# Low parts of the probabilities on GpSimd, and the turns of slice weights and tokens by DMA, in a vision tower layer

### Which function is being tuned?

```python
h = einsum("bnk,ek->bne", patches(x), W) + b                 # 441 tokens of 256 per image
# layer 1: attention over the 32 nearest neighbours
z = layernorm(h)
d2 = x2[:, :, None] + x2[:, None, :] - 2 * z @ z.T           # diagonal raised
adj = top_k(-d2, 32)
q, k, v = split(z @ Wqkv)                                    # 8 heads of 64
attn = softmax(where(adj, q @ k.T * SCALE, -inf))
h = h + (attn @ v) @ Wout + bout
# layer 2: attention over 64 slices per head
z2 = layernorm(h)
fx = z2 @ W_fx + b_fx
sw = softmax(((z2 @ W_x + b_x) @ W_slice + b_slice) / clip(temperature, 0.1, 5.0))
token = (sw.T @ fx) / (sum(sw) + 1e-5)                       # 64 tokens per head
out_slice = softmax(token @ W_q @ (token @ W_k).T * SCALE) @ (token @ W_v)
h = h + (sw @ out_slice) @ W_out + b_out
```

### What does the change do?

GpSimd scales the probabilities in place by the reciprocal sums and subtracts the high part (VectorE did both in one operation for the low part, ScalarE scaled for the high one). ScalarE converts the scaled values. For the normed tokens of images 1 to 3 in the first layer, and of all images in the second, ScalarE and GpSimd take the parts before the turn, and a DMA turns them; the slice weights are turned by DMA straight from their parts. The outputs add up in h2, and the tile res is gone. Small operations of the norms and of the slice softmax move from VectorE to GpSimd. The instruction lists of all engines are in a new order. The number of probability buffers becomes a constant, with the value two.

```diff
...
+PROBS = 2
...
+            def turn_z_parts(use, g, dst):
+
+                sp.wait_ge(z_part_low, 2 * use + g + 1)
+                take_wait()
+                for t in (2 * g, 2 * g + 1):
+                    sp.dma_start_transpose(dst[:, :, :, cols_of(t)].rearrange("p x c n -> p (x c) n"),
+                                           z_parts[:, t, :, :].rearrange("p x n -> p (x n)")).then_inc(z_turned[g], 16)
...
+            def turn_sw(i, t):
+
+                if i > 0 and t == 0:
+                    sp.wait_ge(*rest.holds("out", i - 1, NT - 1))
+                sp.wait_ge(sw_low, i * NT + t + 1)
+                take_wait()
+                if t < NT - 1:
+                    sp.dma_start_transpose(swT[:, :, :, cols_of(t)].rearrange("p x c k -> p (x c) k"),
+                                           sw_hl[:, t, :, :].rearrange("p x n -> p (x n)")).then_inc(swT_in, 16)
...
             def high_parts(i, s):
 
-                act.wait_ge(rec_ready, i * STEPS + s + 1)
...
-                    n = 2 * (s % 2) + j
-                    A_(parts[s % 2][:, 0, j * NP:j * NP + TOKENS], probs[s % 2][:, j, :], ACT.Copy, scale=rec[:, n:n + 1])\
-                        .then_inc(part_high, 1)
+                    act.wait_ge(scaled, i * TILES + 2 * s + j + 1)
+                    A_(parts[s % 2][:, 0, j * NP:j * NP + TOKENS], probs[probs_place(i, s)][:, j, :], ACT.Copy).then_inc(part_high, 1)
...
-            def low_parts(i, s):
-                for j in range(2):
-                    n = 2 * (s % 2) + j
-                    own = slice(j * NP, j * NP + TOKENS)
-                    dve.wait_ge(part_high, i * TILES + 2 * s + j + 1)
-                    V.scalar_tensor_tensor(out=parts[s % 2][:, 1, own], in0=probs[s % 2][:, j, :], scalar=rec[:, n:n + 1],
-                                           in1=parts[s % 2][:, 0, own], op0=ALU.mult, op1=ALU.subtract)\
-                     .then_inc(part_low, 1)
...
-            def low_z2(i, g):
-                dve.wait_ge(z2_high, 2 * i + g + 1)
-                low_part(two_tiles(z2T_of[i][1], g), rest.bank("z2T", i, g)[:, :].rearrange("p (c n) -> p c n", c=EC),
-                         two_tiles(z2T_of[i][0], g)).then_inc(rest.free_of("z2T"), 1)
...
+            def scale_probs(i, s):
+
+                pool.wait_ge(rec_ready, i * STEPS + s + 1)
+                for j in range(2):
+                    n = 2 * probs_place(i, s) + j
+                    G_.tensor_scalar(probs[probs_place(i, s)][:, j, :], probs[probs_place(i, s)][:, j, :], rec[:, n:n + 1], None, ALU.mult)\
+                      .then_inc(scaled, 1)
+
+            def low_parts(i, s):
+
+                pool.wait_ge(scaled, i * TILES + 2 * s + 2)
+                for j in range(2):
+                    own = slice(j * NP, j * NP + TOKENS)
+                    pool.wait_ge(part_high, i * TILES + 2 * s + j + 1)
+                    G_.tensor_tensor(parts[s % 2][:, 1, own], probs[probs_place(i, s)][:, j, :], parts[s % 2][:, 0, own], ALU.subtract)\
+                      .then_inc(part_low, 1)
+
+            def z_low_part(use, g):
+
+                pool.wait_ge(z_part_high, 2 * use + g + 1)
+                two = slice(2 * g, 2 * g + 2)
+                G_.tensor_tensor(z_parts[:, two, 1, :], zf[:, two, :], z_parts[:, two, 0, :], ALU.subtract)\
+                  .then_inc(z_part_low, 1)
...
```

More of the change, by code:

```diff
@@ L220, in build @@
         rstd1, x2row, nb1 = [sb(n, [P, NT]) for n in ("rstd1", "x2row", "nb1")]
-        off1, off2 = sb("off1", [P, 2, NT]), sb("off2", [P, 2, NT])
         zf = sb("zf", [P, NT, E])
-        zT_h, zT_l = [[sb(f"zT_{x}{b}", [P, EC, WIDE], fp16) for b in range(2)] for x in "hl"]
+        z_parts = sb("z_parts", [P, NT, 2, E], fp16)
+        zT = [sb(f"zT{b}", [P, 2, EC, WIDE], fp16) for b in range(2)]
+        zT_h, zT_l = [[x[:, n] for x in zT] for n in range(2)]
         x2 = sb("x2", [P, NP])
@@ L232, in build @@
         v_h, v_l = [sb(n, [P, NT, INNER], fp16) for n in ("v_h", "v_l")]
-        probs = [sb(f"probs{b}", [P, 2, TOKENS]) for b in range(2)]
+        probs = [sb(f"probs{b}", [P, 2, TOKENS]) for b in range(PROBS)]
         parts = [sb(f"parts{b}", [P, 2, 2 * NP], fp16) for b in range(2)]
-        nmx, den, rec = [sb(n, [P, 4]) for n in ("nmx", "den", "rec")]
+        nmx, den, rec = [sb(n, [P, 2 * PROBS]) for n in ("nmx", "den", "rec")]
         probsT = sb("probsT", [P, 2, 2, BLOCKS, NP], fp16)
@@ L425, in turn, with turn_z1, turn_z2 @@
                           .then_inc(turned[s % 2], 16)
+            def turn_z_parts(use, g, dst):
[4 more added lines that the diff above has]
+                                           z_parts[:, t, :, :].rearrange("p x n -> p (x n)")).then_inc(z_turned[g], 16)
+            def turn_z1(i, g):
+                if g == 0 and i >= 2:
+                    for kind in ("gram", "q", "k", "v"):
+                        sp.wait_ge(*front.holds(kind, i - 2, NT - 1))
+                turn_z_parts(z1_use(i), g, zT[i % 2])
+            def turn_z2(i, g):
+                if g == 0 and i == LAST:
+                    for kind in ("gram", "q", "k", "v"):
+                        sp.wait_ge(*front.holds(kind, i - 1, NT - 1))
+                elif g == 0 and i > 0:
+                    for kind in ("logit", "fx", "out"):
+                        sp.wait_ge(*rest.holds(kind, i - 1, NT - 1))
+                turn_z_parts(z2_use(i), g, z2T_of[i])
+            def turn_sw(i, t):
[6 more added lines that the diff above has]
+                                           sw_hl[:, t, :, :].rearrange("p x n -> p (x n)")).then_inc(swT_in, 16)
+                else:
+                    sp.dma_start_transpose(swT3[:, :, :, :].rearrange("p x c k -> p (x c) k"), sw_hl[:, t, 0, :])\
+                      .then_inc(swT_in, 16)
             def store(i, part):
@@ L469, in _ @@
             turn(1, 3)
+            load(2, 3)
+            turn_z2(0, 0)
             turn(1, 4)
+            load(3, 0)
+            turn_z2(0, 1)
+            load(3, 1)
+            turn_z1(2, 0)
+            turn_z1(2, 1)
+            turn_sw(0, 0)
             turn(1, 5)
+            turn_sw(0, 1)
             turn(1, 6)
@@ L591, in norms, with z_whole @@
                    start=True, stop=True).then_inc(front.full_of("x2"), 1)
+            def z_whole(i):
+                if i == 0:
+                    pe.wait_ge(*front.gone("zT", i, 1))
+                else:
+                    for g in range(2):
+                        pe.wait_ge(z_turned[g], 32 * (z1_use(i) + 1))
             def gram(i, t):
@@ L777, in ffn_in @@
                 bank_ = empty(rest, which, i, t)
-                h_, l_ = z2T_of[i]
+                h_, l_ = [z2T_of[i][:, x] for x in range(2)]
                 if t == NT - 1:
@@ L795, in fxs @@
                 ffn_in(i, "fx", wfx_h, wfx_l, ones_fx, t)
-            def turn_sw(i, t):
-                pe.wait_ge(sw_low, i * NT + t + 1)
-                bank_ = empty(rest, "swT", i, t)[:, :].bitcast(fp16)
-                src = sw_hl[:, t, :, :].rearrange("p x n -> p (x n)") if t < NT - 1 else sw_hl[:, t, 0, :]
-                for n in range(2 * PAIRS if t < NT - 1 else PAIRS):
-                    last = nc.tensor.transpose(bank_[:, cols_of(n)], src[:, cols_of(n)], identh_s[:])
-                last.then_inc(rest.full_of("swT"), 1)
             def tokens(i, g):
@@ L978, in _ @@
             proj(0, 3)
-            turn_z2(0, 0)
-            vals(1, 0)
+            tok(2, 0)
+            scores(1, 5)
+            tok(2, 1)
+            qk(1, "k", 2)
+            scores(1, 6)
             vals(1, 1)
+            scores(1, 7)
+            tok(2, 2)
+            tok(2, 3)
             logits(0, 0)
+            vals(1, 2)
+            scores(1, 8)
             logits(0, 1)
+            vals(1, 3)
             qk(1, "k", 3)
-            scores(1, 4)
-            scores(1, 5)
-            tok(2, 2)
             fxs(0, 0)
-            turn_z2(0, 1)
-            tok(2, 3)
-            scores(1, 6)
-            vals(1, 2)
+            fxs(0, 1)
+            fxs(0, 2)
+            scores(1, 9)
             logits(0, 2)
-            vals(1, 3)
-            scores(1, 7)
+            norms(2)
             logits(0, 3)
-            turn_z(2, 0)
-            turn_z(2, 1)
-            fxs(0, 1)
-            scores(1, 8)
-            scores(1, 9)
-            norms(2)
-            fxs(0, 2)
+            gram(2, 0)
+            gram(2, 1)
+            fxs(0, 3)
             qk(2, "q", 0)
             pv(1, 0)
-            gram(2, 0)
-            gram(2, 1)
-            turn_sw(0, 0)
-            qk(2, "k", 0)
-            fxs(0, 3)
-            turn_sw(0, 1)
+            gram(2, 2)
+            gram(2, 3)
             tokens(0, 0)
             tokens(0, 1)
+            qk(2, "q", 1)
             scores(1, 10)
             scores(1, 11)
-            gram(2, 2)
             token_tr(0)
-            gram(2, 3)
-            turn_sw(0, 2)
+            qk(2, "k", 0)
+            qk(2, "k", 1)
```

(397 more changed lines are left out.)

1134 lines of the change are left out of this document (474 added, 660 removed), and 15 rows, old and new, of the table FRONT_SLOTS.

### What does the profiler show before the change?

The page is one execution under the profiler, slowest core; times in us unless marked ns, Lnnn a source line. Parts: engine busy times, 40 slices in busy tenths (PEclk is TensorE's granted clock), DMA queues, the critical chain, the costliest instruction groups (busy, mean ns, idle before and its releaser), DMA issues. The chain is left out here.

```text
span 444.1 us, 9055 instructions; the slowest of 8 cores (438.6 to 444.1 us)
## 1 busy us (share of the span) xinstructions
PE 361.5 (81%) x3056; PEld 219.6 (49%) x3056; DVE 375.6 (85%) x1005; ACT 281.2 (63%) x589; POOL 116.8 (26%) x134
## 2 busy tenths in 40 slices
PE   4768968677788898988999997888789797898685
PEld 1534735222255553554557553545564465475464
DVE  0449999889998999999999999999999999656423
ACT  3261588635963788687845898676668889534341
POOL 4421542911102127403002473000012541024200
PEclk9889999868898998999999999999999999899969
DMA  6695117436673544525655265442336468400101
GB/s 162 148 312 149 35 25 136 87 76 122 110 150 88 92 85 83 84 53 73 85 114 123 55 96 102 84 82 44 68 61 104 90 138 126 85 3 0 42 0 42
DMA packets 123324, 40.14 MB, mean 90 GB/s; under 512 B 109740, under 2 KB 121744, under 8 KB 123280
## 3 DMA queue, kind: packets, MB, share of 16 engines
q1 hardware_dynamic: 123280, 39.57, 44.6%
HBM read 12.06 MB, written 1.81 MB: 31 GB/s over the span
## 5 line engine op out<-in xcount | busy, mean ns | idle before, releaser
L1317 ACT ACTIVATE probs<-probs,nmx 128x441 f32<-128x441 f32 x112 | 72.8, 654 | 22.6 <-DVE nmx L1910 22.4
L1925 DVE SCALAR_TENSOR_TENSOR parts<-probs,rec,parts 128x441 f16<-128x441 f32 x112 | 80.5, 766 | 3.5 <-ACT parts L1328 3.1
L1328 ACT ACTIVATE parts<-probs,rec 128x441 f16<-128x441 f32 x112 | 67.2, 657 | 18.1 <-DVE rec L1918 15.5
L1910 DVE CUSTOM_DVE_ANT_0 probs<-scores,mask 128x441 f32<-128x441 f32 x112 | 63.6, 612 | 0.6 <-DVE parts L1925 0.3
L2589 POOL TENSOR_TENSOR patches_l<-patches,patches_h 128x768 f16<-128x768 f32 x16 | 26.5, 1660 | 100.7 <-ACT patches_h L1243 100.7
L2596 POOL TENSOR_TENSOR rstd<-off,half_s 128x2 f32<-128x2 f32 x16 | 12.2, 761 | 146.8 <-DVE off L1837 146.8
L1879 DVE MATCH_REPLACE8 score<-top,score 128x441 f32<-128x441 f32 x64 | 38.2, 607 | 0.0
L1877 DVE MAX8 top<-score 128x8 f32<-128x441 f32 x64 | 36.2, 609 | 0.0
L531 PE MATMUL front<-wtok_h,patches_h 128*128 128x256 f16 x96 | 26.9, 280 | 8.1 <-DVE wtok_l L1782 3.4
L531 PE MATMUL front<-zT_h,wqkv_h 128*128 128x441 f16 x64 | 23.5, 368 | 10.4 <-DVE score L1863 4.3
L532 PE MATMUL front<-wtok_l,patches_h 128*128 128x256 f16 x96 | 26.9, 280 | 0.0
(11 more groups left out here) (308 smaller groups left out, 1129.5 us busy)
## 6 DMA issues: line engine op xcount, KB each, us to landing
patches<-xt SPq DMA_DIRECT2D x12, 384.0 KB, 5.3
patches<-xt SPq DMA_DIRECT2D x8, 192.0 KB, 4.1
out<-res SPq DMA_DIRECT2D x4, 384.0 KB
probsT<-wqkv SPq DMA_DIRECT2D x1, 1024.0 KB, 8.3
probsT<-parts SPq DMA_TRANSPOSE x62, 4.0
probsT<-wqkv SPq DMA_DIRECT2D x1, 512.0 KB, 9.2
probsT<-wfx SPq DMA_DIRECT2D x1, 512.0 KB, 7.6
probsT<-wxT SPq DMA_DIRECT2D x1, 512.0 KB, 8.3
```

Of the source, the lines that this page charges most:

```text
L1317: A_(probs[s % 2][:, j, :], probs[s % 2][:, j, :], ACT.Exp, scale=-1.0, bias=nmx[:, n:n + 1], accum_out=den[:, n:n + 1]).then_inc(exp_done, 1)
L1328: A_(parts[s % 2][:, 0, j * NP:j * NP + TOKENS], probs[s % 2][:, j, :], ACT.Copy, scale=rec[:, n:n + 1])\
L1910: V.tensor_tensor_reduce(out=probs[s % 2][:, j, :], in0=score_banks[2 * (s % 2) + j][:, 0:TOKENS], in1=mask[i % 2][:, t, 0:TOKENS], scale= ...
L1925: V.scalar_tensor_tensor(out=parts[s % 2][:, 1, own], in0=probs[s % 2][:, j, :], scalar=rec[:, n:n + 1], in1=parts[s % 2][:, 0, own], op0= ...
```

### What were the times without the change?

| | |
|---|---|
| median of 3 runs | 450.08 us (448.38 to 450.32) |
| profiled execution: its own time, span of the slowest core | 446.0 us, 444.1 us |
| spans of the eight cores | 438.6 to 444.1 us |
| granted TensorE clock, core 0 | 0.952 |
| busy: TensorE / VectorE / ScalarE / GpSimd | 361.5 / 375.6 / 281.2 / 116.8 us |
| DMA queue, share of 16 engines | 44.6% |
| DMA turns of the probabilities | 62, median 4.0 us from issue to landing |

### What was expected?

VectorE set the pace before; afterwards no engine was to exceed about 270 of the probability stage's 325 us. At about 90% use the stage closes near 300 us, saving 25: 450 less 25 gives 425 us, range 405 to 447.

### Did it help?

Slower: a run takes 12.3% more time than it did.

The changed kernel takes 503.96 us in the median (502.75 to 508.74), the kernel before beside it 449.35 us: ratio 1.1232, 95% interval 1.1104 to 1.1361. It is 12% slower. In the longest of the four runs the cores of one die were granted a TensorE clock of 0.79 to 0.83, where all others had 0.89 to 0.92, and with it the interval is wide. The profiled span of its slowest core is 501.9 us, against 444.1 us.

A forecast was written before the change was run, and what follows sets the result against it.

The forecast's parts named there:

- the cast of 512 columns at 599 ns: GpSimd's scaling of probabilities, one tile read: estimated 0.52 us each, 58 us for 112, from a cast's row.
- The other terms for GpSimd: Subtractions at 0.95 us, 107 us for 112; 15 us for the tokens; some small additions.
- The total of 305 us: GpSimd's whole load after taking over the moved work, about 305 us, nearly all new work in the probability stage.
- the work that was foretold: VectorE loses 80.5 us of probability low parts, about 9.6 us of token parts, small norm operations: about 99, 277 stay.
- TensorE was to keep 343 us: TensorE loses slice-weight transposes, 8.9 us, and those of the tokens; of 361.5 us perhaps 343 stay.
- The way to the other side: One-input scaling costs GpSimd 0.95 us like two-input work: some 315 of 325 us in stage, kernel 462 us; slower 0.11.
- The stage of the probabilities: The 325 us probability stage was to close near 300 us, 25 us saved.
- 90% of the time: Probability stage: expected to close at about 90% use of its busiest engine, near 300 us.
- the last 60 us: End of the kernel, after the probability stage: keeps its serial chain, so no time saved there.
- about 265 were foretold: GpSimd's work within the 325 us probability stage: about 265 us, as much as TensorE, more than VectorE or ScalarE.

### Why was the prediction wrong?

The forecast was 425 us, 25 us faster than before; 503.96 us were measured, a ratio of 1.1232 (1.1104 to 1.1361).

**The main cause.** The change gives GpSimd 112 scalings of a 128x441 tile of probabilities by a factor per row, 1395 ns each, 154.5 us in all. With them GpSimd is busy 403.9 us, 43.8 to 48.4 of every 50 us from 50 to 450 us, and it sets the pace: followed back from the last instruction, 58% of the chain of work and waits lies on it. Three runs that alter nothing but this scaling show it. Without it the kernel took 427.15 us (GpSimd busy 251.3 us), with it as a two-input multiplication of 922 ns 456.11 us (349.4 us), with it by a constant, 1320 ns, 497.49 us (394.6 us), and as changed 503.96 us (403.9 us). From 1395 to 922 ns GpSimd loses 54.4 us of work and the kernel 46 us of time. VectorE's work beside it does not explain the price: the 112 took 1385 to 1429 ns, and of the eleven that ran while VectorE did nothing, ten took 1388 to 1392 ns.

**What failed.** The step is the term "the cast of 512 columns at 599 ns gives an estimate of 0.52 us, 58 us for 112" scalings. One scaling measured 1395 ns, so the term was 96 us short. Its row was another operation, on a single partition, taken as the price of any operation that reads one tile. The other terms for GpSimd held: the subtractions were put at 107 us and took 112.4, and all the rest was put at 305 - 58 - 107 = 140 us and took 137. The total of 305 us became 404 us through this one term.

The Trainium skill says in "GPSIMD Engine Reference", section "Engine selection", that one-input work on GpSimd is roughly line-rate, and two-input work about twice as slow as on VectorE. For this operation the traces differ from the first half: with one input it took 1395 ns, with two inputs 922 ns, and the measurement decides. The second half fits roughly: a subtraction of 128x512 values with an fp16 output took 688 ns on VectorE in the kernel before, with one input in PSUM, and 1158 ns on GpSimd in the changed one, 1.7 times as long.

**What held.** VectorE gave up the work that was foretold: the durations of its groups of instructions add up to 422 us before and 328 us after, 94 us less, where about 99 us were put down. Its busy time fell by less, from 375.6 to 297.5 us instead of 277, since operations that follow each other overlap in part, so that busy time is less than that sum. TensorE was to keep 343 us and has 346.6 in the kernel without scaling, at a granted clock of 0.943. In the changed kernel the same 2888 matrix products take 365.2 us, as the granted clock of that core is 0.905 (0.888 to 0.914 over the eight cores), against 0.952 before (0.948 to 0.961). In the stretch from 100 to 150 us, where TensorE is busy 30.61 of 50 us and waits for the others, its mean is 0.80 of full speed, a mix of the levels of 2.4 and 1.2 GHz.

**The way to the other side.** The rival named was a scaling at the price of two-input work, 0.95 us, with 462 us for the kernel. The run that is just this, at 922 ns, took 456.11 us. The mechanism was right and its size near; it was given too little weight, and the real price went beyond it.

**The rest of the sum.** The stage of the probabilities, from the first row minimum to the last low part, was to shrink from 325 to about 300 us, with its busiest engine in use 90% of the time, and the last 60 us were to stay. These are the stages of the kernel before, the changed kernel, the one with the two-input scaling and the one without scaling; columns are TensorE, its weight loads, VectorE, ScalarE, GpSimd, then clock, DMA share and GB/s.

```profile
57.00:385.00 328.00, 275.71 (x2322) 160.72 (x2321) 315.81 (x860) 238.64 (x522) 85.25 (x82) 0.96 0.50 91
59.00:443.00 384.00, 279.61 (x2188) 157.74 (x2190) 242.81 (x704) 224.96 (x508) 356.94 (x348) 0.91 0.46 94
56.00:394.00 338.00, 266.69 (x2198) 151.96 (x2200) 243.17 (x705) 226.00 (x509) 303.21 (x349) 0.95 0.54 106
57.00:366.00 309.00, 263.35 (x2262) 152.73 (x2263) 242.29 (x706) 219.50 (x508) 202.99 (x235) 0.96 0.62 116
```

What follows the stage took 59 us in all four, so that step held. In the stage GpSimd had 356.94 us of work where about 265 were foretold, and was in use 93% of it; with the two-input scaling 303.21 us, 90%. So 90% fits where GpSimd sets the pace. Without the scaling the busiest engine was TensorE, 263.35 of 309 us or 85%, so there it was somewhat hopeful. For the price that was put down a straight line between two runs gives an upper estimate: 427.15 us without the scaling and 456.11 us with 100.1 us of it make 427.15 + 58 / 100.1 x 28.96 = 444 us for 58 us. (Upper, because the time rises more steeply further out, by 46 us for the next 54.4 us of work.) Between 427 and 444 us is above the forecast of 425 but inside its range of 405 to 447, so by this estimate it is the price of the scaling that took the time out of the range.

**What was not the cause.** Two buffers of probabilities: with three the kernel took 498.77 us, ratio 1.1181 (1.1142 to 1.122), no gain that can be told from the changed kernel's interval, while VectorE's waits for them fell from 51.7 to 7.9 us. The turns by DMA and the new orders: the kernel without scaling has them all at a ratio of 0.9562 (0.9521 to 0.9602). What of these 4.4% belongs to which of them was not separated.

**What stays open.** With the low parts of the probabilities put back on VectorE in the changed lists, the kernel took 497.63 us with them in one place and 515.33 us with them in another, though GpSimd was busy only 30% of the span or less. That lists made for one split of the work don't serve another is the likely reading; none made for that split was run.

### What carries over to other kernels?

Price a moved operation from a row of the same operation, engine, type and number of partitions; where the profile has none, work the sum out at the dearest neighbour too (here two-input work at 0.95 us, which gave 462 us), and give it real weight when the receiving engine would be full. A total below that of the old busiest engine is not enough, as the work may fall in one stage: VectorE had 376 us before, and 251 us on GpSimd came with a kernel 4.4% faster than before, 349 us with one 2.1% slower (303 us of them in a stage of 338), 404 us with one 12.3% slower. To test one part of a reordered kernel, alter its price in place: undoing it can leave an order that no longer fits, as the two runs with the low parts put back suggest.

### What did the runs show of the hardware?

- GpSimd's one-input TENSOR_SCALAR on 128x441 single-precision values took 1395 ns with a pointer scalar and 1320 ns with a constant; the two-input TENSOR_TENSOR with the factor spread over the row did the same work in 922 ns. The form that reads less took 1.5 times as long. The single copy of 128x512 values on the same engine, its input spread over the row, took 617 ns, so one input is not slow by itself.
- GpSimd's subtraction with an fp16 input and an fp16 output took 1034 ns at that size, 112 ns more than the multiplication in single precision by a factor spread over the row. The types alone don't explain it: at 128x1024 such a subtraction took 2130 ns and an addition in single precision with a spread bias 2350 to 2403 ns.
- The low parts on VectorE, which read two tiles, are stretched only when a GpSimd instruction runs beside them. In the kernel before, the 77 of 112 with none beside took 676 ns in the mean and 695 ns at most, the 35 others 964 ns in the mean and 2752 ns at most. With the low parts back on VectorE it was 77 with at most 686 ns, and 35 with 986 ns in the mean and 2865 ns at most. The timeline of the kernel before (start and length in us) shows the longest, two low parts that take 4.59 us together and end after GpSimd's bias addition does; why an overlap costs this much was not tested.

```profile
85.85 2.13 POOL L2585 TENSOR_TENSOR wlog_l<-swT,wlog_h 128x1024 f16<-128x1024 f32 x1
86.54 4.59 DVE L1925 SCALAR_TENSOR_TENSOR parts<-probs,rec,parts 128x441 f16<-128x441 f32 x2
87.94 2.72 POOL L2626 TENSOR_TENSOR hX<-hX,bout_s 128x1024 f32<-128x1024 f32 x1
```
